# Two-layer gated block on 8 cores: row 0's second root, picks and scores ahead of their neighbours, scan weights loaded by ScalarE, mask bias as one fp32 row

## The chip, the cores and the metric

The kernel runs on all 8 cores of one Trainium2 chip, as one program with different data on each. The metric is the time of one execution on the device in microseconds (us), that of the slowest core. A core has five engines that work side by side and meet by semaphores: TensorE (PE), VectorE (DVE), ScalarE (ACT), GpSimd (POOL) and SyncE (SP), which here only issues transfers.

## The reference, cut to what matters

Sixteen rows of 256 tokens with 128 features go through two layers of two sublayers each. Every sublayer normalises, modulates by per-row shift and scale, computes, and adds its result through a gate:

```python
mod = (silu(c) @ wmod)               # shift, scale, gate: sa, ca, ga, sb, cb, gb
h = layernorm(x) * (1 + ca) + sa
x = x + ga * attn0(h)                # a gated scan over tokens, then Wout and bout
h = layernorm(x) * (1 + cb) + sb
x = x + gb * ffn0(h)                 # see below
x = x + ga * attn1(...)              # 16 heads of 64, rotary, causal softmax
x = x + gb * ffn1(...)               # low rank 32, gelu

# ffn0: in each of 8 groups of 64 hidden features the mask's largest one is used
mask_logits = (x @ m1) @ m2 + mb     # mb: 512 biases
hit = argmax(mask_logits, axis=-1)   # one of 64 in each group
res = relu(x @ w1 at hit) @ w2 at hit + b2
```

## The kernel before

Each core has two rows (row 0 and row 1) of 256 tokens, and takes both through the four sublayers, named SCAN, CHOOSE, ATTEND and GELU. The order on each engine is the order in which its block is written; nothing else schedules. Where one engine needs another's result it waits on a semaphore, and what stands behind the wait on its engine waits too.

A sublayer's start for one row is a chain over several engines. VectorE takes the statistics (`find_stats`, L319), the moments and variance plus epsilon (`find_moments`, L326 and L330). POOL takes the power −1/2 (`find_rstd`, L616), called the root below. VectorE normalises to `xn` (L337), TensorE transposes it (`to_d_major`, L878), and VectorE modulates it to `hT` (L345). "Row 0's second root" is `find_rstd(CHOOSE, 0)`.

In CHOOSE the mask logits are made from `m12`, the product of the two mask weights, with the bias put into the PSUM bank first (`mask_bias`, L937) and the logits added (`find_logits`, L941). The bias is held as three bf16 parts that sum to the fp32 value: POOL splits it (L646, L649), SP spreads the parts over three partitions (L287), and a product with `ones3` adds them. VectorE finds each group's top and its hits (L391, L396), TensorE turns the hits (L955) and finds the first hit of a group (`find_first`, L962), ScalarE copies it to `picked` (L765). TensorE's hidden products (`find_hidden`, L946) run beside this; VectorE's `pick_hidden` (L404) multiplies both to `hid`, and `feed_out` (L970 for its bias, L975) applies `w2`. All six bias products (four of `mask_bias`, one in each `feed_out`) use the three-part form.

The bank that `mask_bias(0, 0)` writes holds gates before, so TensorE waits in front of it for `gate_copied` 8, the last of ScalarE's gate copies (L734). These stand in ScalarE's order behind the rounding of the three attention weights (`round_weights`, L746), each of which waits for its weight's landing.

POOL's order is: both SCAN roots, the signs of the SCAN gate, the bias's parts, the first weight's low part in four pieces (`split_w_attn(0)`, L631), row 0's second root, two narrowings, the second weight, and so on.

For ATTEND, TensorE projects pairs of heads to one of two banks (`project`, L845 to L847); VectorE swaps (L490) and multiplies by the cosine (L493), POOL multiplies by the sine (L671) and adds (L680; for pair 0 VectorE adds, L500). `scores` (L1073) follows, then VectorE's row maxima (L509, L511). `project(2)` needs pair 0 read out of its bank. Row 1 reaches ATTEND by `feed_out(1)`, its gate step on VectorE (`apply_gate`, L360, `add_step`, L306), the next statistics, the root on POOL, and the transposes (L878) that TensorE issues behind seven products that only keep it busy (`keep_warm`, L873). After that, sixteen head pairs follow one another in a loop, and the GELU sublayer ends the program.

SP issues the transfers in this order: row 0's x, the SCAN modulation, row 1's x, the bias, the mask weights, three modulations, `bout` and `woutT`, `w1` and `first`, the three attention weights; then it waits for the bias's parts.

## Time and profile before

| | us |
|---|---|
| median of the runs (lowest to highest) | 130.65 (130.63 to 131.95) |
| the profiled execution | 130.43 |
| its spans, core 0 to core 7 | 124.5, 127.3, 127.3, 127.8, 125.3, 128.0, 127.4, 128.4 |
| its mean granted clock, same order | 1.000, 0.973, 0.987, 0.973, 0.986, 0.973, 0.973, 0.972 |
| TensorE busy, on the page's core (span 127.8) | 114.8 (90%) |
| VectorE, ScalarE, POOL busy | 93.4 (73%), 71.1 (56%), 72.2 (56%) |
| share of the chain that ended last: TensorE, VectorE, transfers | 68%, 11%, 5% |

A span is the time from a core's first to its last instruction. The clock is the share of TensorE's full clock that was granted, 1.00 or 0.50 at any moment. Busy shares are means over a program whose stages have different limits, so the chain of waits and the timelines say more about a moved instruction than they do.

### The profile page before, as it was taken

What the parts mean: (1) busy time and instruction counts of PE and PEld (TensorE: products, weight loads), DVE (VectorE), ACT (ScalarE), POOL (GpSimd) and SP (SyncE); (2) the same over time, 40 slices, a digit from 0 to 9 for tenths busy, and PEclk for the clock granted to TensorE, in tenths of its full rate; (3) what the DMA queues carried; (4) which work ended last, traced back from release to release, by engine and by line L of the source; (5) the groups of instructions that cost most, each with busy time, mean ns of one, the idle gap of its engine ahead of it and who ended that gap; (6) DMA issues with size and microseconds to landing.
All of it is one profiled execution on the core that took longest, in us unless ns stands there. A gap on an engine that the chain in (4) does not pass through costs nothing.

```text
span 127.8 us, 2635 instructions; the slowest of 8 cores (124.5 to 128.4 us)
## 1 busy us (share of the span) xinstructions
PE 114.8 (90%) x824; PEld 86.3 (67%) x824; DVE 93.4 (73%) x362; ACT 71.1 (56%) x215; POOL 72.2 (56%) x82
## 2 busy tenths in 40 slices
PE   5969919999999968899999999999999986969991
PEld 1444808476778844677897789777887755748991
DVE  6977934478967999888779977977989893914411
ACT  4024590033068335767976687668866793954450
POOL 6258599992111488597867959858577770000200
PEclk9999995599999999999999999999999999999999
DMA  5699679000000000000000000000000000000011
GB/s 113 106 277 297 228 233 267 4 5 0 0 0 0 0 0 0 3 8 3 0 5 0 0 0 0 5 0 3 3 5 0 0 5 0 3 0 0 0 41 41
DMA packets 3385, 5.28 MB, mean 41 GB/s; under 512 B 789, under 2 KB 2332, under 8 KB 3372
## 3 DMA queue, kind: packets, MB, share of 16 engines
q1 hardware_dynamic: 3132, 5.06, 13.8%
q0 software_dynamic: 96, 0.07, 0.4%
q8 instruction: 6, 0.10, 0.3%
q14 instruction: 7, 0.06, 0.2%
q10 hardware_dynamic: 144, 0.00, 0.1%
HBM read 4.86 MB, written 0.26 MB: 40 GB/s over the span
## 4 chain that ended last, share of the span: by engine, by line
PE 68%; DVE 11%; DMA 5%; SPq 5%; issue 4%; ACT 3%; POOL 3%; DVEq 0%; ACTq 0%
PE bank L1105 10%; PE bank L1073 9%; PE bank L1085 7%; PE bank L1130 6%; DMA w_attn<-in_w_attn_dram 5%; PE bank L941 4%; PE bank L946 3%; PE bank L1036 3%; PE bank L1090 3%; PE bank L1023 3%; PE bank L845 3%; PE bank L846 2%; PE bank L847 2%; POOL w_lo L631 2%; DVE xn L337 2%
## 5 line engine op out<-in xcount | busy, mean ns | idle before, releaser
L671 POOL TENSOR_TENSOR rope_b<-rope_s,rope_tab 128x512 f32<-128x512 f32 x16 | 20.5, 1280 | 17.3 <-DVE rope_s L490 17.3
L680 POOL TENSOR_TENSOR qk<-rope_a,rope_b 128x512 f32<-128x512 f32 x15 | 19.2, 1282 | 1.2
L795 ACT ACTIVATE turned<-bank 128x512 f32<-128x512 f32 x32 | 17.4, 596 | 4.5 <-PE bank L1090 4.3
L616 POOL TENSOR_TENSOR rstd<-var_eps,minus_half 128x2 f32<-128x2 f32 x8 | 5.7, 707 | 22.7 <-DVE var_eps L330 22.7
L1105 PE MATMUL bank<-turned,val 128*64 128x256 f32 (+1 forms) x128 | 13.9, 338 | 1.7 <-ACT turned L795 1.4
L804 ACT ACTIVATE probs<-bank,nmax 128x256 f32<-128x256 f32 x32 | 15.3, 480 | 0.0
L802 ACT ACTIVATE probs<-bank,nmax 128x128 f32<-128x128 f32 x32 | 11.8, 370 | 6.0 <-DVE nmax L511 6.0
L511 DVE CUSTOM_DVE_ANT_0 bank<-bank,causal 128x256 f32<-128x256 f32 x32 | 14.9, 465 | 0.0
L1073 PE MATMUL bank<-qk 64*128 64x128 f32 (+1 forms) x128 | 14.8, 350 | 0.0
L1105 PEld LDWEIGHTS bank<-turned,val 128*64 128x64 f32 x128 | 7.8, 136 | 9.1 <-issue 4.8
L1085 PE MATMUL bank<-ident,probs 128*128 128x128 f32 x96 | 13.1, 273 | 0.0
L786 ACT ACTIVATE val<-bank 128x256 f32<-128x256 f32 (+1 forms) x12 | 5.5, 455 | 11.6 <-PE bank L1045 11.5
L490 DVE STREAM_SHUFFLE rope_s<-bank 128x512 f32<-128x512 f32 x16 | 11.7, 730 | 0.0
L1085 PEld LDWEIGHTS bank<-ident,probs 128*128 128x128 f32 x96 | 11.0, 141 | 0.3 <-issue 0.3
L845 PE MATMUL bank<-h_hi,w_hi 128*128 128x256 f32 x32 | 10.2, 318 | 1.1 <-DVE rope_a L493 1.1
L509 DVE CUSTOM_DVE_ANT_0 bank<-bank,causal 128x128 f32<-128x128 f32 x32 | 9.5, 297 | 2.1 <-PE bank L1073 2.1
L493 DVE TENSOR_TENSOR rope_a<-bank,rope_tab 128x512 f32<-128x512 f32 x16 | 10.8, 675 | 0.0
L873 PE MATMUL bank<-filler 128*128 128x512 bf16 x30 | 9.3, 445 | 1.4 <-DVE filler L409 1.4
L1073 PEld LDWEIGHTS bank<-qk 64*128 64x128 f32 x128 | 8.4, 186 | 2.4 <-issue 0.9
L759 ACT ACTIVATE hitsT<-bank 128x512 bf16<-128x512 bf16 x4 | 2.3, 596 | 13.3 <-PE bank L955 13.3
L535 DVE TENSOR_TENSOR oT<-bank,turned 128x256 f32<-128x256 f32 x16 | 6.7, 420 | 3.6 <-PE bank L1105 3.6
L631 POOL TENSOR_TENSOR w_lo<-w_attn,w_hi 128x256 fp32r<-128x256 f32 x12 | 8.5, 737 | 1.4 <-ACT w_hi L746 1.4
(135 smaller groups left out, 276.5 us busy)
## 6 DMA issues: line engine op xcount, KB each, us to landing
w_attn<-in_w_attn_dram SPq DMA_DIRECT2D x3, 512.0 KB, 7.6
wmod<-in_wmod_dram SPq DMA_DIRECT2D x4, 192.0 KB, 3.7
w<-in_w_dram SPq DMA_DIRECT2D x2, 256.0 KB, 3.3
rope_tab<-in_rope_dram SPq DMA_DIRECT2D x1, 512.0 KB, 3.8
woT<-in_woT_dram SPq DMA_DIRECT2D x1, 512.0 KB, 5.4
x<-in_x_dram SPq DMA_DIRECT2D x2, 128.0 KB, 3.0
out_dram<-x SPq DMA_DIRECT2D x2, 128.0 KB, 1.8
m<-in_m_dram SPq DMA_DIRECT2D x1, 128.0 KB, 4.1
```

Source lines behind the costliest of these rows:

```text
L490: dve.stream_shuffle(rope_s[:, u % 2, :], project_bank(u)[:, :], SWAP).then_inc(swapped, 1)
L511: dve.tensor_tensor_reduce(s[:, P:3 * P], s[:, P:3 * P], causal[:, :], -1.0, FAR, ALU.add, ALU.min, nmax[:, h % 4, 1:2]).then_inc(nmax_don ...
L631: pool.tensor_tensor(w_lo[:, i, cols], w_attn[:, i, cols], w_hi[:, i, cols].bitcast(F32), ALU.subtract).then_inc(w_split, 1)
L671: pool.tensor_tensor(rope_b[:, u % 2, :], rope_s[:, u % 2, :], rope_tab[:, 2:4, :].rearrange("p a t -> p (a t)"), ALU.mult)\
L680: pool.tensor_tensor(qk[:, u % QK_DEPTH, :], rope_a[:, u % 2, :], rope_b[:, u % 2, :], ALU.add)\
L795: act.activation(turned[:, h % 4, :], turn_bank(u, side)[:, :], ACT.Copy).then_inc(turned_out, 1)
L802: act.activation(probs[:, h % 4, 0:P], s[:, 0:P], ACT.Exp, bias=nmax[:, h % 4, 0:1], scale=-1.0, accum_out=rsum[:, h % 4, 0:1])
L804: act.activation(probs[:, h % 4, P:3 * P], s[:, P:3 * P], ACT.Exp, bias=nmax[:, h % 4, 1:2], scale=-1.0, accum_out=rsum[:, h % 4, 1:2]).th ...
L845: pe.matmul(psum, w_hi_, m_hi, start=True, stop=False)
L1073: last = pe.matmul(score_bank(h)[:, at], pair[:, queries], pair[:, keys], start=True, stop=True)
L1085: pe.transpose(turn_bank(u, side)[:, cols], probs[:, h % 4, cols], ident[:, :])
L1105: last = pe.matmul(weigh_bank(u)[side, kt * P:T], val[:, t, kt, head * DH:(head + 1) * DH], turned[:, h % 4, 2 * kt * P:(2 + kt) * P], sta ...
```

## The change

It does five things.

1. POOL's `find_rstd(CHOOSE, 0)` goes ahead of the first weight's pieces, which now wait for row 0's `xn`. On VectorE, row 0's CHOOSE normalise goes ahead of row 1's SCAN gate step, and the four clearing memsets of the low-rank weights go from the SCAN statistics to a place right ahead of that normalise. Row 0's SCAN normalise goes ahead of row 1's SCAN statistics.
2. `wg`, `bg`, `bout` and `woutT` are issued by ScalarE, not by POOL and SP.
3. The bias is one fp32 row, `bias`, in a cleared 128-partition tile, loaded by SP behind a wait for the memsets; POOL's splitting and the three spreading transfers are gone, and the six bias products take fp32 `ones` and `bias`.
4. In CHOOSE, `pick_hidden(0, ...)` goes ahead of row 1's modulate on VectorE, and `feed_out(0)` ahead of `find_logits(1, 0)` on TensorE.
5. In the lead-in to ATTEND, `project(2)` and `scores(0)` go ahead of `feed_out(1)` on TensorE, and the row maxima of pair 0 ahead of row 1's gate step on VectorE.

```diff
-            sp.dma_start(full(bias_rows), a["bias_rows"]).then_inc(s_bias, 16)
+            sp.wait_ge(cleared, 1)
+            sp.dma_start(bias[0:1, :], a["bias"]).then_inc(s_bias, 16)
...
-            sp.wait_ge(cleared, 1)
-            for dst, name in ((bout[0:1, :], "bout"), (full(woutT), "woutT")):
-                sp.dma_start(dst, a[name]).then_inc(s_scan_w, 16)
...
-            sp.wait_ge(bias_split, 5)
-            for i in range(3):
-                sp.dma_start(bias3[i:i + 1, :].rearrange("o (c n) -> o c n", n=P), bias_part[:, i, :])\
-                  .then_inc(s_bias3, 16)
...
-            dve.memset(ones3[:, :], 0.0)
...
-            dve.memset(bias3[:, :], 0.0)
+            dve.memset(bias[:, :], 0.0)
...
-            for tile in (u1T, v1, u2T, v2):
-                last = dve.memset(tile[:, :], 0.0)
-            last.then_inc(rank_cleared, 1)
+            normalise(SCAN, 0)
             dve.wait_ge(s_x[1], 16)
             find_stats(SCAN, 1)
             find_moments(SCAN, 1)
-            normalise(SCAN, 0)
...
             modulations(CHOOSE)
+            for tile in (u1T, v1, u2T, v2):
+                last = dve.memset(tile[:, :], 0.0)
+            last.then_inc(rank_cleared, 1)
+            normalise(CHOOSE, 0)
             apply_gate(SCAN, 1, bank[SCAN_Y[1]][:, 0:T])
             add_step(dve, SCAN, 1)
-
-
-            normalise(CHOOSE, 0)
...
             normalise(CHOOSE, 1)
-            modulate(CHOOSE, 1, bank[4][:, 0:T])
             for half in range(2):
                 pick_hidden(0, half)
+            modulate(CHOOSE, 1, bank[4][:, 0:T])
...
-            pool.dma_start(full(wg), a["wg"]).then_inc(s_wg, 16)
-            pool.dma_start(bg[:, :], a["bg"].to_broadcast([P, 1])).then_inc(s_wg, 16)
...
+            act.dma_start(full(wg), a["wg"]).then_inc(s_wg, 16)
+            act.dma_start(bg[:, :], a["bg"].to_broadcast([P, 1])).then_inc(s_wg, 16)
...
+            act.wait_ge(cleared, 1)
+            act.dma_start(bout[0:1, :], a["bout"]).then_inc(s_scan_w, 16)
+            act.dma_start(full(woutT), a["woutT"]).then_inc(s_scan_w, 16)
...
-                pe.matmul(bank[1 + 2 * r + j][:, :], ones3[:, :], bias3[:, 0:F], start=True, stop=False)
+                pe.matmul(bank[1 + 2 * r + j][:, :], ones[:, :], bias[:, 0:F], start=True, stop=False)
...
-            pe.wait_ge(s_bias3, 48)
+            pe.wait_ge(s_bias, 16)
```

On POOL, this stood between the SCAN gate's signs and the second weight's pieces (`bias_part` and `bias_rows` are the bias and its parts, `w_lo` the weight's low part, `rstd` the root):

```order
L624 TENSOR_SCALAR gate_sign<-gate_raw 128x256 [waits gate_signs]
L646 CAST bias_part<-bias_rows 5x128 [waits bias_rows_loaded]
L649 TENSOR_TENSOR bias_rows<-bias_rows,bias_part 5x128 [waits bias_split_step]
L646 CAST bias_part<-bias_rows 5x128 [waits bias_split_step]
L649 TENSOR_TENSOR bias_rows<-bias_rows,bias_part 5x128 [waits bias_split_step]
L646 CAST bias_part<-bias_rows 5x128 [waits bias_split_step]
L631 TENSOR_TENSOR w_lo<-w_attn,w_hi 128x256 [waits attention_weight_rounded]
L631 TENSOR_TENSOR w_lo<-w_attn,w_hi 128x256 x3
L616 TENSOR_TENSOR rstd<-var_eps,minus_half 128x2 [waits eps_row0]
L655 CAST ident_bf<-ident 128x128 [waits identity_loaded]
L657 CAST first_bf<-first 128x128 [waits choice_weights_loaded]
```

This stands there now:

```order
L609 TENSOR_SCALAR gate_sign<-gate_raw 128x256 [waits gate_signs]
L601 TENSOR_TENSOR rstd<-var_eps,minus_half 128x2 [waits eps_row0]
L616 TENSOR_TENSOR w_lo<-w_attn,w_hi 128x256 [waits attention_weight_rounded,xn_row0]
L616 TENSOR_TENSOR w_lo<-w_attn,w_hi 128x256 x3
L631 CAST ident_bf<-ident 128x128 [waits identity_loaded]
L633 CAST first_bf<-first 128x128 [waits choice_weights_loaded]
L616 TENSOR_TENSOR w_lo<-w_attn,w_hi 128x256 [waits attention_weight_rounded]
```

The five instructions of the bias are gone, and the root has moved from behind the four pieces to ahead of them; the first piece has one wait more.

On TensorE, between row 1's CHOOSE transposes and the feed-out of row 0, before (`hitsT` makes the first choices, `m` is `m12`, `w` is `w2`):

```order
L937 MATMUL bank<-bias,ones 128x512
L962 MATMUL bank<-hitsT,first_bf 128x256 [waits choose_hitsT_row0]
L962 MATMUL bank<-hitsT,first_bf 128x256 x3
L941 MATMUL bank<-m,hT 128x512 [waits h_row1]
L970 MATMUL bank<-bias,ones 128x256 [waits choose_picked_row0,feed_forward_output_weight_loaded]
L975 MATMUL bank<-w,hid 128x128 [waits choose_hid_row0]
L975 MATMUL bank<-w,hid 128x128
L975 MATMUL bank<-w,hid 128x128 [waits choose_hid_row0]
```

And now:

```order
L918 MATMUL bank<-bias,ones 128x512
L943 MATMUL bank<-hitsT,first_bf 128x256 [waits choose_hitsT_row0]
L943 MATMUL bank<-hitsT,first_bf 128x256 x3
L951 MATMUL bank<-bias,ones 128x256 [waits choose_picked_row0,feed_forward_output_weight_loaded]
L956 MATMUL bank<-w,hid 128x128 [waits choose_hid_row0]
L956 MATMUL bank<-w,hid 128x128
L956 MATMUL bank<-w,hid 128x128 [waits choose_hid_row0]
```

Row 1's first logits product, which stood between the first choices and row 0's feed-out, is behind the feed-out; the bias products read the fp32 tiles.

On VectorE, from pair 0's cosine product in the lead-in to ATTEND, before:

```order
L493 TENSOR_TENSOR rope_a<-bank,rope_tab 128x512
L500 TENSOR_TENSOR qk<-rope_a,rope_b 128x512 [waits attend_turned_cos,attend_turned_sin]
L490 STREAM_SHUFFLE rope_s<-bank 128x512 [waits attend_qk_ps]
L493 TENSOR_TENSOR rope_a<-bank,rope_tab 128x512
L360 TENSOR_TENSOR step<-bank,gate 128x256 [waits y_row1,gates]
L306 TENSOR_TENSOR x<-x,step 128x256 [waits gated_row1]
L490 STREAM_SHUFFLE rope_s<-bank 128x512 [waits attend_added_by_dve,attend_qk_ps]
```

And now (`ISA` rows are the row maxima of a head):

```order
L478 TENSOR_TENSOR rope_a<-bank,rope_tab 128x512
L475 STREAM_SHUFFLE rope_s<-bank 128x512 [waits attend_added_by_dve,attend_qk_ps]
L494 ISA bank,nmax<-bank,causal 128x128 [waits attend_scores]
L494 ISA nmax 128x1
L496 ISA bank,nmax<-bank,causal 128x256
L496 ISA nmax 128x1
L478 TENSOR_TENSOR rope_a<-bank,rope_tab 128x512
L494 ISA bank,nmax<-bank,causal 128x128 [waits attend_scores]
L494 ISA nmax 128x1
L496 ISA bank,nmax<-bank,causal 128x256
L496 ISA nmax 128x1
L349 TENSOR_TENSOR step<-bank,gate 128x256 [waits y_row1,gates]
```

The maxima of both heads of pair 0 have come in between, and row 1's gate step (`step`, `x`) has gone behind them and behind the whole rotation of pair 2.

## Rows read from the trace of the kernel before

**Rows 1.** Which cores, span and granted clock: core, us, clock.

```profile
core 0: 124.5 us, clock 1.000
...
core 7: 128.4 us, clock 0.972
```

**Rows 2.** Chain of waits, core 7: start us, us, what.

```profile
7.09 7.40 DMA w_attn<-in_w_attn_dram
...
15.65 2.96 POOL w_lo L631 x4
...
19.32 0.61 DVE xn L337 x2
```

**Rows 3.** Timeline of VectorE, core 7, early part: start us, us, instruction, idle before.

```profile
2.97 0.27 DVE L417 MEMSET b_gated<- 128x256 f32 x1
...
14.84 0.17 DVE L330 TENSOR_SCALAR var_eps<-mean_var 128x2 f32<-128x2 f32 x1
```

**Rows 4.** Timeline of TensorE, core 7, row 0's mask logits.

```profile
19.98 0.69 PE L878 MATMUL bank<-ident,xn 128*128 128x128 f32 x2 [3.48 <-DVE xn L337]
...
22.02 1.01 PE L937 MATMUL bank<-bias,ones 128*128 128x512 bf16 x2
...
22.83 3.26 PE L941 MATMUL bank<-m,hT 128*128 128x512 f32 x4
```

**Rows 5.** Stretches, core 7: us; busy (x) of PE, PEld, DVE, ACT, POOL; PEclk; DMA; GB/s.

```profile
18.80:25.60 6.80, 5.62 (x16) 3.71 (x17) 3.03 (x14) 1.13 (x5) 6.72 (x11) 0.50 0.57 153
...
40.00:56.00 16.00, 14.08 (x102) 10.40 (x100) 14.22 (x46) 9.62 (x27) 10.04 (x9) 1.00 0.01 2
```

**Rows 6.** Stretches of core 1 (first line) and core 0 (second line).

```profile
21.70:25.10 3.40, 3.40 (x6) 1.60 (x5) 1.95 (x4) 0.00 (x0) 3.32 (x6) 0.50 0.57 158
...
12.00:28.00 16.00, 13.73 (x82) 9.50 (x82) 11.65 (x35) 7.36 (x14) 14.69 (x24) 1.00 0.52 161
```

**Rows 7.** Timeline of TensorE, core 1 (first line) and core 0 (second line).

```profile
19.85 0.44 PE L878 MATMUL bank<-ident,xn 128*128 128x128 f32 x2 [1.37 <-DVE xn L337]
...
18.56 0.44 PE L878 MATMUL bank<-ident,xn 128*128 128x128 f32 x2 [2.13 <-DVE xn L337]
```

**Rows 8.** Timeline of TensorE, core 7, feed-out and lead-in to attention.

```profile
31.26 2.05 PE L975 MATMUL bank<-w,hid 128*128 128x128 f32 x16
...
33.15 0.38 PE L937 MATMUL bank<-bias,ones 128*128 128x512 bf16 x1
...
33.36 1.02 PE L941 MATMUL bank<-m,hT 128*128 128x512 f32 x2
...
34.22 1.03 PE L946 MATMUL bank<-hT,w 128*128 128x256 f32 x4
...
42.56 0.28 PE L970 MATMUL bank<-bias,ones 128*128 128x256 bf16 x1
...
46.64 0.93 PE L1073 MATMUL bank<-qk 64*128 64x128 f32 x8
...
48.62 0.36 PE L845 MATMUL bank<-h_hi,w_hi 128*128 128x256 f32 x1 [1.06 <-DVE rope_a L493]
...
51.40 0.44 PE L878 MATMUL bank<-ident,xn 128*128 128x128 f32 x2 [0.32 <-DVE xn L337]
```

**Rows 9.** One stretch of VectorE's line 427 alone, core 7.

```profile
4.49:5.88 1.39, 1.27 (x4) 1.00 0.64 131
```

**Rows 10.** Timeline of ScalarE, core 7.

```profile
19.51 0.42 ACT L734 ACTIVATE gate_size<-bank 128x256 f32<-128x256 f32 x1
...
29.81 1.09 ACT L765 ACTIVATE picked<-bank 128x512 bf16<-128x512 f32 x2 [0.65 <-PE bank L962]
```

**Rows 11.** Timeline of SP's issues, core 7.

```profile
2.58 0.55 SPq L274 DMA_DIRECT2D m1T<-in_m1T_dram  x1
```

**Rows 12.** Timeline of VectorE, core 7, rotation of the first head pairs.

```profile
42.58 0.68 DVE L493 TENSOR_TENSOR rope_a<-bank,rope_tab 128x512 f32<-128x512 f32 x1
...
44.61 0.67 DVE L493 TENSOR_TENSOR rope_a<-bank,rope_tab 128x512 f32<-128x512 f32 x1
```

More of the change, by code:

```diff
@@ L642, in _ @@
             gate_sign_of(SCAN)
[L644 to L651 removed]
+            find_rstd(CHOOSE, 0)
+            pool.wait_ge(each["xn"][0], nth("xn", CHOOSE))
             split_w_attn(0)
[L653 removed]
             pool.wait_ge(s_ident, 16)
@@ L968, in feed_out @@
                 pe.wait_ge(L[CHOOSE]["picked"][r], 2)
-                pe.matmul(bank[1 + 2 * r][:, 0:T], ones3[:, :], bias3[:, F:F + D].unsqueeze(1).to_broadcast([P, NT, D]),
+                pe.matmul(bank[1 + 2 * r][:, 0:T], ones[:, :], bias[:, F:F + D].unsqueeze(1).to_broadcast([P, NT, D]),
                           start=True, stop=False)
@@ L1147, in _ @@
             first_v(1)
+            project(2)
+            scores(0)
             feed_out(1)
             first_v(2)
-            project(2)
             first_v(3)
-            scores(0)
             project(3)
@@ L1219 @@
         "woutT": i["L0_attn_Wout"].T,
-        "bias_rows": np.concatenate([i["L0_ffn_mb"].reshape(F), i["L0_ffn_b2"]]).reshape(-1, P),
+        "bias": np.concatenate([i["L0_ffn_mb"].reshape(F), i["L0_ffn_b2"]]).reshape(1, -1),
         "b2": i["L1_ffn_b2"].reshape(1, D),
```

29 lines of the change are left out of this document (7 added, 22 removed).

## Prediction, made before the changed kernel ran

> **What bounds the kernel now.** I read the spans of the cores first [rows 1]: 128.4 us on core 7, the slowest, but 124.5 on core 0 in the same execution. The profiled run took 130.43 us, so 2.0 lie outside core 7's span; the median of the runs shown is 130.65, 0.2 above it. My sum is made on core 7's 128.4, plus 2.0. A difference of 1% (1.3 us) is about what a measurement of this kernel can tell from none.
>
> The chain of waits of core 7 [rows 2] shows the early bound: the first attention weight lands at 14.49, ScalarE rounds it, POOL subtracts in four pieces (2.96), and only then takes row 0's second root (18.61), which the normalise at 19.32 needs. VectorE had the variance at 15.01 [rows 3]. TensorE idles 3.48 before the transposes at 19.98 [rows 4]. From there it works nearly without a break: bias products at 22.02, logits from 22.83, hidden products from 26.09 (the logits' 22.83 plus 3.26).
>
> The stretches with the granted clock [rows 5, 6] say why core 0 is 3.9 us shorter. Core 7 is at 0.50 (1.2 GHz) from 18.8 to 25.6, core 1 from 21.7 to 25.1, core 0 at 1.00 (2.4 GHz) throughout. Before it, TensorE idled 3.48 on core 7 [rows 4], 1.37 on core 1 and 2.13 on core 0 [rows 7]. So an idle of 1.4 has been followed by a fall and one of 2.1 has not: length alone doesn't decide it. At the upper level the logits' group takes 0.86 a product (33.36 to 34.22, [rows 8]); at the lower one 3.26 for two, ends included.
>
> **The root ahead of the weight pieces.** VectorE's order becomes variance, four memsets, normalise. The four memsets take 1.4 us [rows 9] for 1,280 columns. The root (0.7) lies under them. First row 0 normalises ahead of row 1's statistics, which puts these 0.2 behind x's landing; I carry that. So variance 15.2, memsets to 16.8, normalise 16.8 to 17.4 instead of 19.32 to 19.92: 2.5 us earlier. POOL's pieces start behind it, not at 15.65, and end at about 20.3; its next root (row 1's) comes 20.3 − 19.3 = 1.0 later than before, since the first root used to end at 19.3; TensorE asks for it only behind the hidden products.
>
> But 2.5 is not what TensorE gains. After two transposes and the modulation products (1.4 us at the upper clock; 2.04 at the lower, [rows 4]) it is at 18.8, and the bias products wait for ScalarE's last copy of a gate from the bank they overwrite. That ended at 19.93 [rows 10], and hangs on the landing of the weights, not on the root. The landing moves too. SP now waits for the memsets (the last ended at 3.24, [rows 3]; plus 0.1 to 0.2, since bias holds twice the elements of before at 1.1 ns a column and two small memsets go) in front of the bias's issue, and the next, m1T, goes from 2.58 [rows 11] to about 3.9, and all behind it by 1.3; two issues, 0.8, leave for ScalarE, so the weights are issued about 0.45 later than 7.09. Bounds: 0, if the engines were full anyway, and 1.3, if what waits behind the stall stays that late. I take 0.45: copies end at 20.4. The bias products start there, not at 22.02: a gain of 1.6 to 1.8.
>
> **Scan weights by ScalarE.** Four more issues on its queue, two before the sigmoid's table and two behind its first work, each about the 0.55 of SP's [rows 11]; they lie under ScalarE's wait for TensorE. woutT lands earlier, but row 0's step comes when VectorE has worked off the scan. Nothing; with the cover gone, 0.55 an issue. The Trainium skill (DMA: Bandwidth & Descriptors, Issuing engines are not separate DMA queues) says that transfers started by different engines still share the same DMA engines; by that these two loads take nothing off the weights' way. No row of the kernel before shows it, and no term goes by it.
>
> **The bias as one fp32 row.** This removes five POOL instructions ahead of the weight's pieces, under POOL's wait for the first weight to be rounded, so worth nothing now, and three small transfers. It changes six products on TensorE from bf16 to fp32. The bf16 one at 33.15 takes 0.21 to the next start, an fp32 product of the same 128x512 shape 0.86 [rows 8]: plus 0.65 each for four; the two of 128x256 about half, 0.31 each. That is 3.2 us at the upper clock, and nothing hides them: each is on TensorE, in program order, in a stage in which it doesn't idle. Not shown is a bias product in fp32 itself; the bounds are 0 (it lies in a wait) and 0.65, and I take 0.65 where no wait stands beside it.
>
> First pair: two bias products and two logits are now four of 0.86, 3.44, from 20.4: hidden products at 23.85 with the clock up, against 26.09. With the clock down for 3.4 us, as on core 1, half of that is lost: 25.5. I take this: TensorE would idle twice, from about 16.5 to 17.4 and from 18.8 to 20.4, and of the three cores shown two fell, on 1.4 and 3.5; one fall among eight cores is enough for the slowest. **Term 1: 25.5 − 26.09 = −0.6.**
>
> **Row 0's picks and feed-out ahead of row 1's logits.** Row 1's two bias products: +1.3. The first choice products end at about 29.8; ScalarE's two copies end at 30.90 [rows 10], so TensorE, which filled this with row 1's first logits, now waits 1.1; then bias 0.43, eight products 1.72 (2.00 before, with 0.28 of waiting for hid, [rows 8]), then the logits, 0.86: 4.1 instead of 3.5 (29.8 to 33.3). VectorE's next step for row 0 waits behind the top and hits of row 1, whose logits are now later, but TensorE has 3.4 us of other work until it asks for that, and I find it covered by 0.7. **Term 2: 1.3 + 0.6 = +1.9.** If the cover fails it is up to 2.6.
>
> **Scores ahead of row 1's feed-out.** TensorE is at feed_out at 42.56 [rows 8]. Now project(2) stands there, and needs row 0's rotated pair out of its bank: VectorE's rope_a ends at 43.26 [rows 12]. Wait 0.7. Scores need the second pair, whose rope_a ends at 45.28: work 0.7, wait 1.3, so scores start at 45.3, not 46.64. Behind them stands everything that row 1 needs: feed-out (2.15), values (1.4), project(3) (0.7), the warm-keeping products (1.65), and only then the transposes that began at 51.40. That is two waits of 2.0 in the place of two of 1.4 (1.06 and 0.32, [rows 8]) and 0.3 for the bias: 0.4 to 1.0, I take **Term 3: +0.7.** Earlier scores bring nothing, since the next use of them stands behind these transposes.
>
> Two waits of 0.7 and 1.3 so near each other invite the clock's fall, which idles of 1.06 and 0.32 did not bring on (core 7 is at 1.00 from 40 to 56, [rows 5]), and 1.37 on core 1 did [rows 6, 7]. A fall of 3.4 costs 1.7 in full work, less where the idle itself lies in it. **Term 4: +1.2**, bounds 0 and 1.7.
>
> The loops behind are bound by TensorE at the same pace, so a shift at their start is a shift of the end. Sum: −0.6 + 1.9 + 0.7 + 1.2 = +3.2; 128.4 + 3.2 + 2.0 = 133.6 us, 2.3% above 130.65.
>
> **Rivals.**
> - *The clock stays up everywhere.* Hidden products at 23.85, no term 4: −2.2 + 1.9 + 0.7 = +0.4, 130.8 us, no change. For it: the long idle is cut in two, each shorter than core 0's 2.13. Against: core 1's 1.37. Chance 0.23. The Trainium skill (TensorE: Matmul & The Clock Gate, Why this matters for your kernels) warns of long idle gaps between bursts alone; by that advice none is left, and the time would be this one.
> - *Only the early fall.* 133.6 − 1.2 = 132.4. Chance 0.19.
> - *A long early fall,* as core 7's 6.8, or weights that land 1.3 late: hidden products at 26.4 to 26.8, 134.5 to 135. Chance 0.08.
> - *Faster: the gate copies are not late.* If the landings spread so that the copies end by 18.8 (cores differ there: core 0 began its transposes 1.4 ahead of core 7, at 18.56, [rows 7]), the second idle is gone, and the clock stays with it: hidden products at 22.2, −3.9 + 2.6 = −1.3, 129.1 us. It decides from about 18.9 on the slowest core; 1.0 before the copies of now. The queue moves the other way. Chance 0.10.
>
> **Numbers.** The forecast, both falls on the slowest core, has 0.40. It holds 132.8 to 134.4 by itself. The range goes down to the full clock (130.8, less 0.45 if the weights are not late) and up to 135.2 with the long fall. Faster by over 1% is the last rival, 0.10; within 1% (129.3 to 132.0) the full clock and a little of the single fall, 0.26; slower the rest, 0.64.
>
> **What would show it.** The normalise of row 0 at about 17.4; TensorE's bias products starting with ScalarE's last gate copy; 0.86 us each; a wait of 1.1 before feed_out(0); scores(0) at about 1.3 earlier against project(0) and the transposes of row 1 no earlier; stretches at 0.50 near 19 to 25 and after the scores. It is wrong if the fp32 bias costs little, if the copies end early, or if no core falls: then the slowest span is near 129.

## The result, and the profile after

The change makes the kernel slower by 5.5%, more than twice what was forecast. Executions in which the cores of one die ran at a lower clock, or which lay over 1.5% above the fastest, are left out of every ratio, here and below.

| | before | after |
|---|---|---|
| median of the runs shown (lowest to highest), us | 131.30 (130.63 to 132.34) | 138.24 (137.87 to 140.22) |
| ratio, 95% interval | | 1.055 (1.044 to 1.067) |
| the profiled execution | 130.43 | 137.87 |
| span of its slowest core | 128.4 (core 7) | 136.1 (core 4) |
| TensorE, VectorE, ScalarE, POOL busy on the page's core | 114.8, 93.4, 71.1, 72.2 | 118.6, 94.3, 71.1, 68.4 |

The cores' spans and granted clocks after:

```profile
core 4: 136.1 us, clock 0.975
...
core 6: 133.3 us, clock 0.987
```

The fastest core is now 4.9 above the slowest of before [rows 1], so a rare bad core doesn't explain it. The 7.7 between the two slowest cores can be laid out over three stages by TensorE's timeline, from the start of row 0's hidden products to its first projection for ATTEND to `scores(1)`, the scores of row 0's second head pair, which stand right behind row 1's transposes:

| | before, core 7 | after, core 4 | difference | forecast | mean of the eight cores, before and after |
|---|---|---|---|---|---|
| hidden products start | 25.92 | 26.26 | +0.3 | −0.6 | 24.24, 26.36: +2.1 |
| to the first projection | 13.72 | 16.59 | +2.9 | +1.9 | 13.99, 16.37: +2.4 |
| to `scores(1)` | 12.12 | 16.59 | +4.5 | +0.7, and +1.2 for the clock | 12.11, 15.37: +3.3 |
| the rest, to the end | 76.6 | 76.7 | 0 | 0 | 76.66, 76.90: +0.2 |

Most is in the last of the three stages. The means show what the two slowest cores hide: core 7 of before was the latest of its eight at the hidden products, and a core starts them 2.1 us later on average. The first two stages, TensorE on core 4 (columns as in [rows 4]):

```profile
16.93 0.44 PE L859 MATMUL bank<-ident,xn 128*128 128x128 f32 x2 [0.44 <-DVE xn L326]
...
21.02 2.98 PE L918 MATMUL bank<-bias,ones 128*128 128x512 f32 x4 [2.86 <-ACT gate_size L715]
23.80 2.62 PE L922 MATMUL bank<-m,hT 128*128 128x512 f32 x4
26.26 1.89 PE L927 MATMUL bank<-hT,w 128*128 128x256 f32 x8
...
30.92 0.60 PE L943 MATMUL bank<-hitsT,first_bf 128*128 128x256 bf16 x4
32.56 0.67 PE L951 MATMUL bank<-bias,ones 128*128 128x256 f32 x2 [1.05 <-ACT picked L746]
33.07 1.95 PE L956 MATMUL bank<-w,hid 128*128 128x128 f32 x16
...
35.72 1.02 PE L918 MATMUL bank<-bias,ones 128*128 128x512 f32 x2
...
37.43 1.03 PE L927 MATMUL bank<-hT,w 128*128 128x256 f32 x4
...
42.85 0.38 PE L826 MATMUL bank<-h_hi,w_hi 128*128 128x256 f32 x1
```

The earlier root did its work: the transposes begin at 16.93, not at 19.98, with 0.44 of idle where 3.48 stood [rows 4]. Then TensorE waits 2.86 for the last gate copy and starts the bias products at 21.02, 1.0 earlier than before. "x4" and "f32" in their row are the two fp32 products as the profile counts them.

The middle stage of before, core 7, beside its rows in [rows 8]:

```profile
29.39 0.60 PE L962 MATMUL bank<-hitsT,first_bf 128*128 128x256 bf16 x4
...
39.64 0.38 PE L845 MATMUL bank<-h_hi,w_hi 128*128 128x256 f32 x1
```

From the first choices to row 1's second 128x512 bias product it took 3.76 (29.39 to 33.15) and now takes 4.80 (30.92 to 35.72). From row 1's second hidden products to the first projection it takes 5.42 in both (34.22 to 39.64, 37.43 to 42.85).

The lead-in of the same core:

```profile
46.62 0.36 PE L826 MATMUL bank<-h_hi,w_hi 128*128 128x256 f32 x1 [0.69 <-DVE rope_a L478]
...
48.63 1.17 PE L1054 MATMUL bank<-qk 64*128 64x128 f32 x8 [1.07 <-DVE rope_a L478]
...
50.75 2.83 PE L956 MATMUL bank<-w,hid 128*128 128x128 f32 x16
...
59.07 0.44 PE L859 MATMUL bank<-ident,xn 128*128 128x128 f32 x2 [1.73 <-DVE xn L326]
```

The waits of 0.69 and 1.07 stand where they were forecast. The third, 1.73 for row 1's `xn`, was 0.32 before [rows 8]. VectorE on the same core, around it:

```profile
55.41 0.17 DVE L319 TENSOR_SCALAR var_eps<-mean_var 128x2 f32<-128x2 f32 x1
56.40 2.62 DVE L326 TENSOR_SCALAR xn<-x,mean_var,rstd 128x128 f32<-128x128 f32 x2 [0.82 <-POOL rstd L601]
```

And POOL's timeline there:

```profile
55.66 0.71 POOL L601 TENSOR_TENSOR rstd<-var_eps,minus_half 128x2 f32<-128x2 f32 x1 [5.05 <-DVE var_eps L319]
56.33 1.27 POOL L647 TENSOR_TENSOR rope_b<-rope_s,rope_tab 128x512 f32<-128x512 f32 x1
57.67 1.26 POOL L656 TENSOR_TENSOR qk<-rope_a,rope_b 128x512 f32<-128x512 f32 x1
```

The normalise takes 2.62 for two instructions that take 0.47 for row 0's (16.41, the same core). It ends when POOL's two instructions behind the root end. In VectorE's old order, row maxima and a rotation stood between variance and normalise; now the normalise waits for the root directly, and POOL's rotation of the next pair, which needs nothing more, starts at the same moment. Before, on core 7, the normalise started 0.3 before the first of POOL's two ended (48.64 to 49.92), and so met little more than the second; VectorE's line and then POOL's:

```profile
49.61 1.73 DVE L337 TENSOR_SCALAR xn<-x,mean_var,rstd 128x128 f32<-128x128 f32 x2
```

```profile
50.00 1.26 POOL L680 TENSOR_TENSOR qk<-rope_a,rope_b 128x512 f32<-128x512 f32 x1
```

The clock, stretches of core 4 (columns as in [rows 5]):

```profile
22.00:25.00 3.00, 3.00 (x5) 1.35 (x4) 0.00 (x0) 0.00 (x0) 2.92 (x5) 0.50 0.02 7
49.10:52.50 3.40, 3.40 (x16) 2.64 (x14) 1.98 (x10) 0.00 (x0) 1.43 (x2) 0.51 0.02 5
```

and core 6, the one core whose clock stayed up in the early stage:

```profile
17.00:28.00 11.00, 8.92 (x42) 5.59 (x43) 6.21 (x19) 3.92 (x10) 10.69 (x17) 1.00 0.42 131
46.00:48.60 2.60, 2.60 (x12) 1.77 (x13) 1.50 (x6) 0.00 (x0) 1.75 (x2) 0.50 0.02 6
```

and core 0, whose clock fell while TensorE still waited for the gate copy and came back only at about 26.5:

```profile
20.00:26.00 6.00, 5.00 (x6) 2.17 (x7) 0.00 (x0) 0.94 (x4) 5.92 (x10) 0.50 0.32 81
```

So seven cores fell to 1.2 GHz early (six did before), four of them (0 to 3) for 6.8 us, with hidden products at 26.9 to 27.3. Two (4 and 6) fell in the lead-in, core 4 both times. Cores 5 and 7 fell once more from 58.3 to 61.6, right behind their 1.73 of waiting for row 1's `xn`; their rest takes 77.5 and 77.6, not 76.7.

### The profile page after: what moved, and what is told of

It is laid out like the page before. It is cut to its first block, busy times and chain, and to the rows that moved or that the text cites. A ratio compares the mean times of both kernels' runs of the same rounds, so it can differ in the third digit from the quotient of the medians.

```text
span 136.1 us, 2638 instructions; the slowest of 8 cores (133.3 to 136.1 us)
## 1 busy us (share of the span) xinstructions
PE 118.6 (87%) x830; PEld 88.1 (65%) x830; DVE 94.3 (69%) x360; ACT 71.1 (52%) x215; POOL 68.4 (50%) x75
## 4 chain that ended last, share of the span: by engine, by line
PE 61%; DVE 11%; issue 8%; DMA 6%; ACT 6%; SPq 3%; POOL 2%; DVEq 0%; ACTq 0%; POOLq 0%
PE bank L1086 9%; PE bank L1054 8%; PE bank L1066 7%; DMA w_attn<-in_w_attn_dram 6%; PE bank L1111 6%; PE bank L918 3%; PE bank L1017 3%; PE bank L1071 3%; PE bank L1004 3%; DVE xn L326 2%; PE bank L922 2%; PE bank L826 2%; PE bank L827 2%; PE bank L828 2%; PE bank L1024 2%
## 5 line engine op out<-in xcount | busy, mean ns | idle before, releaser
L776 ACT ACTIVATE turned<-bank 128x512 f32<-128x512 f32 x32 | 17.4, 596 | 4.5 <-PE bank L1071 4.3
L475 DVE STREAM_SHUFFLE rope_s<-bank 128x512 f32<-128x512 f32 x16 | 11.7, 729 | 0.0
L326 DVE TENSOR_SCALAR xn<-x,mean_var,rstd 128x128 f32<-128x128 f32 x16 | 7.8, 528 | 3.4 <-POOL rstd L601 3.4
```

The lines of the kernel that those rows point to most:

```text
L475: dve.stream_shuffle(rope_s[:, u % 2, :], project_bank(u)[:, :], SWAP).then_inc(swapped, 1)
L776: act.activation(turned[:, h % 4, :], turn_bank(u, side)[:, :], ACT.Copy).then_inc(turned_out, 1)
```

## The experiments

Sixteen kernels ran. Ratios are to the kernel before, in runs on the same chip, with 95% intervals. "Lead-in" is the stretch from the first projection to `scores(1)`, "middle stage" the one from row 0's hidden products to the first projection; a gate copy's time is the start of ScalarE's last one in the early stage, as a mean over the eight cores of the profiled execution.

### From the changed kernel backwards

**e1_pool_after_xn.** POOL's rotation waits for the normalise.

```diff
                     find_rstd(ATTEND, 1)
+                    pool.wait_ge(each["xn"][1], nth("xn", ATTEND))
                 times_sine(u)
```

> The changed kernel with one wait more on POOL: pair 2's sine product waits until VectorE has normalised row 1 for ATTEND. In the changed kernel that normalise takes 2.62 us, with POOL's rotation of pair 2 running at the same time, and 0.60 where POOL is idle; TensorE then idles 1.7 in front of row 1's transposes (core 4). Theory A (the lead-in lost more than forecast because VectorE and POOL slow each other there): the normalise falls to about 0.6, the transposes begin 1.7 earlier (bounded by the warm-keeping products), and the time goes from 138.2 to about 136.5. Theory B (the loss is TensorE's waits and the clock, and the normalise is hidden): no change, or 0.6 slower, since pair 2's rotation starts later.

Measured: 1.028 (1.013 to 1.043), against 1.055. VectorE on core 4, and then POOL:

```profile
54.84 0.60 DVE L326 TENSOR_SCALAR xn<-x,mean_var,rstd 128x128 f32<-128x128 f32 x2 [0.82 <-POOL rstd L601]
```

```profile
54.10 0.70 POOL L601 TENSOR_TENSOR rstd<-var_eps,minus_half 128x2 f32<-128x2 f32 x1 [3.44 <-DVE var_eps L319]
55.52 1.27 POOL L647 TENSOR_TENSOR rope_b<-rope_s,rope_tab 128x512 f32<-128x512 f32 x1 [0.72 <-DVE xn L326]
```

The same two instructions take 0.60 once POOL stands still, and the lead-in is 13.03 on cores without a fall, where it was 14.97. One wait that delays POOL gives back 1.94 us. This is the largest single cost in the lead-in. It is 1.5% of 131 us; the two ratios lie 2.7% apart, but with intervals of 1.2 and 1.5% to either side, so the stretch is the firmer figure.

**e2_leadin_back.** The lead-in in the order of before, all else changed.

```diff
-            project(2)
-            scores(0)
             feed_out(1)
             first_v(2)
+            project(2)
             first_v(3)
+            scores(0)
...
-            row_max(0)
...
             next_stats(CHOOSE, 1)
             rotate_cos(2)
+            row_max(0)
```

> The changed kernel with the order of the lead-in to ATTEND of before, on TensorE and VectorE. By the prediction's terms 3 and 4 this gives back 0.7 to 1.9 us: 136.3 to 137.5. Theory A: from row 0's first projection to scores(1) the changed kernel took 16.6 us on core 4 and before 12.1; giving that back is 4 to 4.5: about 134.

Measured: 1.021 (1.010 to 1.033). The lead-in is back at 12.13, as before, with an fp32 bias product in it: in this order that product lies under waits and costs nothing.

**e3_picks_back.** Part 4 undone.

```diff
             normalise(CHOOSE, 1)
+            modulate(CHOOSE, 1, bank[4][:, 0:T])
             for half in range(2):
                 pick_hidden(0, half)
-            modulate(CHOOSE, 1, bank[4][:, 0:T])
...
             find_first(0, (1, 2))
+            find_logits(1, 0)
             pe.wait_ge(s_w2, 16)
             feed_out(0)
-            find_logits(1, 0)
```

> The changed kernel with find_logits(1, 0) ahead of feed_out(0) again, and row 1's modulate ahead of pick_hidden. The prediction's share for this step is 0.6 less 0.3 of bias that stays: 0.3 to 0.6 us, 137.7. A rival: VectorE's gate step of row 0, which waited behind row 1's top and hits, comes earlier, and with it everything up to ATTEND: 1.5 us, 136.7.

Measured: 1.046 (1.038 to 1.054), whose interval overlaps that of the changed kernel; the middle stage is 15.53 as a mean of the cores where it was 16.37. From the first choices to row 1's second bias product it takes 3.94, not 4.80. The order costs 0.86.

**e4_sp_late.** SP's wait for the memsets and the bias's transfer go behind the modulations.

```diff
-            sp.wait_ge(cleared, 1)
-            sp.dma_start(bias[0:1, :], a["bias"]).then_inc(s_bias, 16)
...
                 load_modulation(n)
+            sp.wait_ge(cleared, 1)
+            sp.dma_start(bias[0:1, :], a["bias"]).then_inc(s_bias, 16)
             for dst, name in ((w1, "w1"), (first, "first")):
```

> The changed kernel with SP's wait for the memsets and the bias's transfer behind the mask weights and the modulations. In the changed kernel the last gate copy ended at 20.97 on core 4, 0.6 later than forecast, and TensorE idled 2.86 for it. If the stall of SP made the attention weights late, the copies end about 1 us earlier, and the time is 137.2 or less (more if the clock then stays up: up to 1.7 more). If the transfers are bound by their own rate, nothing changes: 138.2.

Measured: 1.032 (1.020 to 1.045), whose interval just touches that of the changed kernel. SP issues the attention weights at 6.1 instead of 7.6, and the last gate copy starts at 19.13 instead of 20.41. TensorE on core 0:

```profile
19.72 1.98 PE L918 MATMUL bank<-bias,ones 128*128 128x512 f32 x4 [1.25 <-ACT gate_size L715]
21.54 1.88 PE L922 MATMUL bank<-m,hT 128*128 128x512 f32 x4
```

The idle is 1.25 where the same core had 2.98, and on none of the eight cores of the profiled execution does the clock fall behind it: the logits' group takes 1.88 on all, where it took 2.62 on core 4 and 2.86 on core 0. SP's stall had brought both. Two things eat part of the gain: the clock now falls in the lead-in on four cores (1, 2, 5, 7) where it had on two, and on five cores TensorE waits 0.36 to 1.17 for row 1's `xn`, which makes the middle stage 16.97 as a mean, not 16.37.

### Single parts on the kernel before

**e5_root_alone.** POOL's root and VectorE's normalise and memsets, as in the change.

```diff
-            split_w_attn(0)
             find_rstd(CHOOSE, 0)
+            pool.wait_ge(each["xn"][0], nth("xn", CHOOSE))
+            split_w_attn(0)
...
             modulations(CHOOSE)
+            for tile in (u1T, v1, u2T, v2):
+                last = dve.memset(tile[:, :], 0.0)
+            last.then_inc(rank_cleared, 1)
+            normalise(CHOOSE, 0)
             apply_gate(SCAN, 1, bank[SCAN_Y[1]][:, 0:T])
```

> The kernel before with only the move of the root (POOL's root, the wait of the weight's pieces, VectorE's normalises and memsets). By the prediction row 0's normalise comes 2.5 earlier, and TensorE's bias products start behind ScalarE's last gate copy, at 19.9 instead of 22.0. If the clock stays up on all cores: the slowest span falls to that of core 0 before, 124.5 to 125, or 127 us. If it falls as in the changed kernel: about 1 faster than before, 129.6. If POOL's later pieces cost something later, no change.

Measured: 0.991 (0.987 to 0.995), a gain of 1.2 us. On the three cores whose clock stayed up until row 1's transposes (3, 4, 7) a wait of 1.5 to 1.8 shows behind it; TensorE on core 3:

```profile
21.43 1.89 PE L945 MATMUL bank<-hT,w 128*128 128x256 f32 x8
...
26.34 0.44 PE L877 MATMUL bank<-ident,xn 128*128 128x128 f32 x2 [1.52 <-DVE xn L337]
```

and POOL on the same core:

```profile
20.59 2.77 POOL L629 TENSOR_TENSOR w_lo<-w_attn,w_hi 128x256 fp32r<-128x256 f32 x4
...
24.86 0.71 POOL L614 TENSOR_TENSOR rstd<-var_eps,minus_half 128x2 f32<-128x2 f32 x1
```

Row 1's root stands behind the second weight's pieces, and is now what TensorE waits for; on the others TensorE comes later and waits 0.24 at most. The root was moved past one queue only to leave the next one exposed.

**e9_root_and_row1_root.** e5, with row 1's root ahead of these pieces too.

```diff
+            find_rstd(CHOOSE, 1)
             split_w_attn(1)
             gate_sign_of(CHOOSE)
-            find_rstd(CHOOSE, 1)
```

> The kernel before with the root's move, as in the run root alone, and row 1's CHOOSE root one place earlier on POOL, ahead of the second weight's pieces. In the run root alone TensorE stood 4.9 to 5.2 us between its first hidden product and row 1's transposes on cores without a fall, and 3.2 before; POOL's root for row 1 ended at 25.6. If that root is the new bound, it ends at 21.3 and the stretch is 3.3 again: 1 to 2 us less than root alone, a ratio of about 0.98 to before. If another wait stands behind it, no change from 0.991.

Measured: 0.983 (0.975 to 0.990), a gain of 2.3 us. The wait is gone (hidden products to row 1's transposes 3.0 to 3.7, where the three cores of e5 had 4.9 to 5.2). The intervals of e5 and e9 overlap a little, so the 1.1 us between them rests on the vanished wait more than on the times.

**e6_bias_alone.** The fp32 bias, loaded behind the wait that SP has anyway.

```diff
-                pe.matmul(bank[1 + 2 * r + j][:, :], ones3[:, :], bias3[:, 0:F], start=True, stop=False)
+                pe.matmul(bank[1 + 2 * r + j][:, :], ones[:, :], bias[:, 0:F], start=True, stop=False)
...
             sp.wait_ge(cleared, 1)
+            sp.dma_start(bias[0:1, :], a["bias"]).then_inc(s_bias, 16)
```

> The kernel before with only the bias as one fp32 row (loaded behind SP's existing wait for the memsets, so that nothing is stalled early). The prediction has four products longer by 0.65 and two by 0.31: 3.2 us at the upper clock, and 1.3 more if the first pair runs at the lower one: 134 to 135. If POOL's freed time or the waits hide them: 131 to 132.

Measured: 1.021 (1.014 to 1.027). TensorE on core 4:

```profile
20.36 1.96 PE L918 MATMUL bank<-bias,ones 128*128 128x512 f32 x4
22.16 1.88 PE L922 MATMUL bank<-m,hT 128*128 128x512 f32 x4
```

0.90 a product by the two starts, where a bf16 one takes 0.21 [rows 8]. The middle stage is 15.44 as a mean of the cores; on core 0 of before, which had no fall, it was 13.91, so +1.5. It divides into 0.65 for each of row 1's two products and 0.19 for the one in `feed_out(0)` (3.94 where 3.75 stood).

**e7_picks_alone.** Part 4 alone (e3's diff, the other way).

> The kernel before with only row 0's picks and feed-out ahead of row 1's first logits. By the prediction TensorE waits 1.1 for ScalarE and does the logits behind: plus 0.3 to 0.6 us, about 131.2. If VectorE's later gate step of row 0 is what TensorE then waits for: plus 1.5, 132.2.

Measured: 1.015 (1.000 to 1.029), just clear of none; the middle stage is 15.40 as a mean, +1.4 to the mean of before, with all products in bf16. TensorE on core 7 waits where forecast:

```profile
29.27 0.27 PE L970 MATMUL bank<-bias,ones 128*128 128x256 bf16 x1 [1.05 <-ACT picked L765]
```

From the first choices to the second bias product it takes 4.62, 0.86 more than before, the same as in e3. Another 0.52 stands between the second hidden products and the first projection (5.94 where it was 5.42), in small waits in front of row 0's transposes and of the turned hits.

**e8_leadin_alone.** Part 5 alone (e2's diff, the other way).

> The kernel before with only the lead-in's order changed (project(2) and scores(0) ahead of feed_out(1), row maxima ahead of row 1's gate step). Prediction's terms: plus 0.4 to 1.9. Theory A, with VectorE's normalise of row 1 at 2.6 under POOL's rotation of pair 2: plus 3.5 to 4.5, about 134.5 to 135, and the normalise's duration in the trace is 2.6 and not 1.6 as before.

Measured: 1.027 (1.018 to 1.037). The lead-in is 14.57 on cores without a fall and 16.15 with one, and row 1's normalise takes 2.62, as in the changed kernel. So this part brings its cost by itself.

**e11_sp_stall_alone.** SP's wait for the memsets moved ahead of the bias's load.

```diff
+            sp.wait_ge(cleared, 1)
             sp.dma_start(full(bias_rows), a["bias_rows"]).then_inc(s_bias, 16)
...
-            sp.wait_ge(cleared, 1)
             for dst, name in ((bout[0:1, :], "bout"), (full(woutT), "woutT")):
```

> The kernel before with only SP's wait for the memsets moved ahead of the bias's transfer (still the three-part form), as the changed kernel has it. The prediction gave the stall 0.45 us at the attention weights. Moving it back in the changed kernel gave 1.2 to 1.7 earlier gate copies. If the stall alone does this, the first weight lands 1.2 to 1.6 later, row 0's root behind its pieces too, and the time rises by as much: 132.5 to 133, a ratio of 1.01. If it needs the other transfers of the changed kernel beside it: no change.

Measured: 1.006 (1.002 to 1.010), 0.8 us slower. The weights are issued at 8.10 instead of 6.98, and the last gate copy starts at 20.09 instead of 19.02. The 1.1 of the stall arrives whole at the copy. Row 0's transposes, which hang on the same weight by way of POOL's pieces and the root, begin at 20.15 as a mean of the cores instead of 19.23.

**e12_before_pool_after_xn.** e1's wait in the kernel before.

> The kernel before with only the wait on POOL (pair 2's sine product behind row 1's ATTEND normalise). The normalise takes 1.73 there beside POOL's sum of pair 2, and 0.60 without. TensorE waits 0.32 for it behind the warm-keeping products, so at most 0.3 us is to be had: ratio 0.997 to 1.0. If pair 2 then comes late for its scores, up to 0.6 slower.

Measured: 0.997 (0.993 to 1.002). The lead-in shrinks from 12.12 to 11.6: the collision was there before, at 0.5 us, though the time shows no difference.

**e15_act_loads_alone.** The four loads by ScalarE, which I had costed at nothing.

```diff
             act.dma_start(full(cT), a["cT"]).then_inc(s_c, 16)
+            act.dma_start(full(wg), a["wg"]).then_inc(s_wg, 16)
+            act.dma_start(bg[:, :], a["bg"].to_broadcast([P, 1])).then_inc(s_wg, 16)
...
+            act.wait_ge(cleared, 1)
+            act.dma_start(bout[0:1, :], a["bout"]).then_inc(s_scan_w, 16)
+            act.dma_start(full(woutT), a["woutT"]).then_inc(s_scan_w, 16)
```

> The kernel before with only the four loads of wg, bg, bout and woutT moved to ScalarE; SP keeps its wait for the bias's parts. The prediction costed this at nothing. With it SP issues the attention weights about 0.8 earlier (two issues less, at 6.2). Theory A: the copies follow, so the last one starts 0.3 to 0.8 earlier than 19.02 and the time is the same or up to 0.5% faster. Theory B (ScalarE's issues delay the weights or the copies): the last copy stays at 19.0 or is later, and the time is the same or slower.

Measured: 1.012 (1.007 to 1.017), slower. SP issues the weights 0.7 earlier (6.30), yet the last gate copy starts at 19.24. And row 0's SCAN normalise, which stands behind row 1's statistics and so behind row 1's x, starts at 7.80 as a mean of the cores, against 6.88 before and 6.75 to 7.04 in e7, e8, e11 and e12. On the slowest core, 6, another collision stands behind it. VectorE:

```profile
15.97 2.77 DVE L303 TENSOR_TENSOR x<-x,step 128x256 f32<-128x256 f32 x1
```

POOL:

```profile
15.67 2.78 POOL L628 TENSOR_TENSOR w_lo<-w_attn,w_hi 128x256 fp32r<-128x256 f32 x4
```

This addition takes 0.42 where POOL is quiet; here it spans POOL's four pieces. It needs no late load: on core 6 of e7, whose early stage is that of before, it takes 2.76 at 15.54 beside four pieces at 15.24. So how much of the 1.2% is the late normalise and how much a chance meeting of these two isn't shown. In the changed kernel this place is safe, as POOL's pieces wait for the normalise behind it, and the SCAN normalise no longer waits for row 1's x.

### What delays the gate copies

**e13_hold_after** and **e14_hold_bias.** With the bias's parts, SP also lost a wait, and it now issues `w2`, the tables and `woT` (1.4 MB) from 9.3 to 11.7, right behind the attention weights; before, it issued the last of them at 17.0 to 18.5. These two kernels put a wait back, in the changed kernel and in e6.

```diff
+            sp.wait_ge(s_attn_w[0], 16)
             sp.dma_start(full(w2), a["w2"]).then_inc(s_w2, 16)
```

> The changed kernel, with SP waiting for the first attention weight's landing before it issues w2, the rotary table, the causal mask and woT, as the wait for the bias's parts made it do before. Theory A (the attention weights are late because 1.4 MB issued right behind them shares the DMA engines): the last gate copy starts 0.4 to 0.8 earlier than in the changed kernel (mean over the cores 20.41), at about 19.6 to 20.0, the bias products with it, and the ratio falls from 1.055 by 0.004 to 0.015. Theory B (ScalarE's own issues delay them): the copy stays at 20.4 and the ratio too.

> The kernel before with the fp32 bias alone, plus the same wait of SP for the first attention weight in front of w2. With the bias alone the last gate copy started at 19.49 as a mean of eight cores, against 19.02 before, with the weights issued at the same moment. Theory A: it goes back to 19.0, and the DMA engines' busy share between 7 and 20 us falls from 0.99 to about 0.8; ratio 1.016 to 1.018, where the bias alone had 1.0205. Theory B, or chance: it stays at 19.5.

Measured: e13 took 138.4 and 138.3 in the two executions that count (too few for an interval), with the copy at 20.68 where the changed kernel had 20.41; e14 1.013 (0.995 to 1.031), with the copy at 19.77 where e6 had 19.49. The copy comes earlier in neither: this theory falls. The ratio of e14 alone couldn't tell.

**e16_mended.** The changed kernel with the mends of e1, e4 and e13 together.

> The changed kernel with three mends at once: POOL waits for row 1's xn behind its root, SP waits for the first attention weight in front of w2, and SP's wait and the bias's transfer stand behind the modulations. All of the change's own orders are kept. If the costs add up: 2.6% from the first, about 2% from the third, 0.5 to 1% from the second, so a ratio of 1.000 to 1.015 to the kernel before; the last gate copy at about 18.7, row 1's xn 0.60. What is left above 1 would then be the fp32 bias (2%) and the orders (1 to 2%), less the earlier root (1%). If the second adds nothing, 1.010 to 1.020.

Measured: 1.027 (1.011 to 1.042), outside what was expected. The normalise is mended (0.60), but the last gate copy starts at 19.55, not at 18.7; on core 0 the copy still makes TensorE wait 2.29 and the clock falls. Core 5, at a clock of 1.000, has a span of 129.3, cores 0 and 3, which fell, 133.3 and 133.0: the mends are there, and the slowest core loses part of them to the clock. As in e4, TensorE also waits for row 1's `xn` once the copy is early, 1.03 to 1.19 on cores 1, 4, 6 and 7: row 1's root is exposed again. The mends of e1 (2.7%) and e4 (2.3%) give 2.8% together; whether that is less than their sum, the intervals don't say.

**e10_best.** e9, with the gate copies ahead of the rounding of the second and third weight, and POOL's wait of e1.

```diff
+                    pool.wait_ge(each["xn"][1], nth("xn", ATTEND))
...
-            for i in range(2):
-                round_weights(i)
+            round_weights(0)
...
-            round_weights(2)
             copy_gates(CHOOSE, 7, 0, bank_done=ATTEND)
...
             copy_gates(GELU, 1, 0)
+            for i in range(1, 3):
+                round_weights(i)
```

> The kernel before with both roots early on POOL, ScalarE's gate copies ahead of the rounding of the second and third weight, and POOL's sine product of pair 2 behind row 1's normalise. The last gate copy should end at about 17.5 to 18.5 instead of 19.3 to 20.1, so TensorE's bias products follow the modulation products without a wait, the hidden products begin at about 20.5 to 21, and the clock has no long idle to fall on: spans of 124 to 125, a ratio of 0.965 to 0.975. If the copies now wait for TensorE's gate products or the first weight's landing as long as before, it is as the run with both roots, 0.98.

Measured: 0.976 (0.967 to 0.984), faster than both kernels. In the profiled execution (129.1 us; the four that the ratio rests on took 126.8 to 128.5) seven spans are 123.3 to 124.7, and core 3, with a clock of 0.985, has 126.6. TensorE on core 0:

```profile
18.06 0.59 PE L937 MATMUL bank<-bias,ones 128*128 128x512 bf16 x2
19.12 1.95 PE L941 MATMUL bank<-m,hT 128*128 128x512 f32 x4 [0.47 <-DVE hT L345]
20.91 1.89 PE L946 MATMUL bank<-hT,w 128*128 128x256 f32 x8
```

The last copy now starts at 16.99 on this core, so the bias products no longer wait for it, and the hidden products start 5 us earlier than on core 7 before; against the same core 0 before, whose clock never fell, it is 0.9 us. Its ratio and that of e9 don't differ beyond their intervals.

## Why the prediction missed

The sign was right, and so were most of the places where time would go; the size was not: +3.2 forecast, +7.7 measured between the slowest cores, and 138.24 lies above the range's 135.2.

**Term 3, the lead-in, is the step that failed most: +0.7 forecast, +2.9 measured without a fall** (12.12 to 14.97). Its two waits came out as said (0.69 and 1.07 for 0.7 and 1.3). What failed is the sentence that behind them stands only a fixed list of work "and only then the transposes": I didn't follow VectorE and POOL behind the scores. e1 shows that 1.94 of the 14.97 is the normalise that POOL's rotation stretches, and that without it the lead-in is 13.03, 0.9 over the 12.12 and within the bounds of 0.4 to 1.0 that I gave. That is in part luck, as 0.5 of such a collision lay in the 12.12 already (e12): with POOL's wait in both orders, it is 13.03 against 11.6. So of the 2.85 half is a collision that grew from 0.5 to 1.94, and half is TensorE's waits and the fp32 bias. POOL's code would have told: the root of row 1 stands right ahead of the sine of pair 2, and VectorE's new order has that pair's swap done long before.

**Term 4, the clock in the lead-in.** A fall costs 1.6 (14.98 on core 0, 16.59 on core 4; 14.57 and 16.15 in e8), near the upper bound of 1.7, where I took 1.2. It came on two of eight cores, and one of them set the end. Two more fell behind the 1.73, a place that the prediction doesn't have, and lost 0.9 there.

**Term 1, −0.6 forecast, +0.3 measured between the slowest cores, +2.1 between the means.** The transposes came as said (16.93 for 17.4), and the bias products do start with the last gate copy, but that ends at 20.97, not at 20.4. The issue of the weights came as forecast (on core 4 at 7.63, 0.65 later than before; 0.45 said). The failed step is the next one, that the copies follow the issue: they start 1.4 later, as if the 0.8 for two issues that leave had not counted. e11 shows the stall arriving whole at the copies (1.12 at the issue, 1.07 at the copy), and e15 shows that 0.7 saved at the issue brings nothing there. Six kernels with the old place of SP's wait and w2's issue start the last copy at 19.0 to 19.3; the changed kernel and its four variants with the early wait at 20.4 to 20.8. A gain and a loss on this queue are not worth the same; why the earlier issue brings nothing is not settled. The early fall of the clock, which I had counted in, came on seven of eight cores, and is gone with the stall in e4's profiled execution. I had it at 3.4 us; on cores 0 to 3 it lasted 6.8 and put their hidden products at 26.9 to 27.3, where I had said 25.5.

**Term 2, +1.9 forecast, +2.9 measured between the slowest cores, +2.4 between the means.** The fp32 bias was priced rightly, 1.3 + 0.2 against 1.5 in e6. The order was not: 0.86 in e3 and again in e7, where I had about 0.4. Its one large wait, 1.05, is as forecast (1.1). The sum beside it was off at both ends: it put 3.5 where its own rows give 3.35 (29.8 to 33.15), and 4.1 for what took about 0.3 more. The cover that I claimed for VectorE's next step for row 0 held in the changed kernel: from the second hidden products to the first projection it takes 5.42 in both. It failed in e7, by 0.52. The 0.5 that the slowest cores show beyond the means lies ahead of all this, between the hidden products and row 1's transposes (3.04 on core 7 before, 3.52 on core 4).

**The loads by ScalarE, at nothing,** were wrong on the kernel before, where e15 costs 1.2%. In the changed kernel they weren't taken out, so their share there is open; the normalise that they delay is moved out of their way by the same change.

**Row 1's root on POOL, 1.0 later "behind the hidden products".** It did no harm in the changed kernel, whose other delays covered it (29.78, no wait). With the root alone it is what three cores wait for, 1.5 to 1.8 each (e5), and it comes back as soon as the copy is early again (up to 1.17 in e4, 1.19 in e16).

**The rivals.** The full clock everywhere (130.8) fell: behind the wait for the gate copy the clock was lost on seven cores. The Trainium skill (TensorE: Matmul & The Clock Gate, Why this matters for your kernels) warns of long idle gaps between bursts. The falls here came behind 2.86 early on core 4, but also behind 0.69 and 1.07 in the lead-in and 1.37 on core 1 before [rows 7]; core 6 had 1.94 early and kept its clock. The measurement decides: one gap's length doesn't tell. The long early fall, to which I gave 0.08 with hidden products at 26.4 to 26.8, came on four cores at 26.9 to 27.3; the slowest core was another one, with two short falls. The faster rival, copies that end by 18.8, names a real mechanism, though in this kernel the copies moved the other way; e10 brings it about by ScalarE's order.

The single parts add up: −0.9, +2.1, +1.5, +2.7, +0.6 and +1.2% for root, bias, picks, lead-in, stall and loads are 7.2%, against 5.5 (4.4 to 6.7) together; with the loads' part, whose victim the change moves away, left out, 6.0%. Both agree with it within the intervals of the parts, of which e7's alone is 1.4% to either side, so the sum can't tell whether the parts act on one another.

## What to carry to other kernels

When an instruction is moved so that it waits for another engine directly, look at what that engine does next: what stands behind the releasing instruction starts at the same moment and can hold up the one that was released. A producer that is moved ahead of a queue leaves the next wait in line exposed, so the whole chain has to be followed (here gate copies, then row 1's root) before the gain is booked. And a wait put into the queue that issues transfers can reach a landing far behind it in full (e11), while issues taken off the same queue give nothing back there (e15).

## What the runs showed of the hardware

- VectorE's normalise of two 128x128 fp32 tiles took 0.60 with POOL quiet, 1.73 beside the last 0.3 of one 128x512 POOL instruction and the whole of another (1.26), and 2.62 beside two (1.27 and 1.26); an fp32 addition of 128x256 took 0.42 with POOL quiet. The Trainium skill (SBUF — State Buffer, SBUF: two separate sides) says that VectorE and GpSimd share a pair of ports by an exclusive lock, held for a whole instruction by the one that starts first; it names VectorE's instructions with two inputs in SBUF and those in a mode that uses both ports. By that rule the loser waits for POOL's whole instructions, and the traces agree: 2.62 is POOL's 2.53 and little more. Delaying the POOL side by 0.7 removed it (e1).
- The price of one meeting isn't fixed. The same addition beside POOL's four pieces took 2.77 on core 6 of e15, as if it lost to all four, but 0.85 on core 7 before, where the pieces took 2.96 together [rows 2] and not 2.78:

```profile
15.81 0.85 DVE L306 TENSOR_TENSOR x<-x,step 128x256 f32<-128x256 f32 x1
```

- Eight cores run the same program, and the clock falls on some of them behind the same waits: after 0.7 and 1.1 in the lead-in on two of eight, in e4 on four, in e8 on five. The slowest core counts, so a wait that costs one core in four a fall of 1.6 can cost the program nearly that.
- An fp32 product of 128x512 takes 0.86 to 0.90, a bf16 one 0.21. For a bias row that is four times the price for the same result, where the parts were made by an engine that had the time.
